# Length-8192 Hadamard transforms in two matmul passes through memory, and ten weight sums moved beside the output projection

## Chip, cores and metric

One Trainium2 chip, 8 cores, one program. Each core computes 1024 tokens (half a sequence of one of four batches) and needs nothing from the others; a core of a second half also reads the first half's tokens for its start state. The metric is the device time of the slowest core in microseconds.

## What is computed

A gated-linear-attention layer and an HBitLinear feed-forward layer, each with a layer norm before and after and a residual sum:

```python
x = x + layernorm(attn(layernorm(x)))
x = x + layernorm(ffn(layernorm(x)))

def fwht(x):          # Walsh-Hadamard over the last axis, scaled by 1/sqrt(n)
def act_quant(x):     # per token: scale = 127/max|x|; round(x*scale)/scale
def weight_quant(w):  # scale = mean|w|; clip(round(w/scale), -1, 1)*scale
def h_bitlinear(x, w):
    return einsum('bsh,oh->bso', act_quant(fwht(x)), weight_quant(w))
# hidden 2048, inner 8192
gate, up = h_bitlinear(h, w_gate), h_bitlinear(h, w_up)
return h_bitlinear(silu(gate) * up, w_down)
```

The transform before w_down is over 8192 elements, and the maximum of its result, per token, must be known before anything is quantised. mean|w| of each of the three 8192x2048 matrices must be known before its first ternary tile.

## The kernel before

Every engine's program is written out by hand over a common list of steps; semaphores join the engines. The attention half ends with the output projection, steps -32 to -1 (32 units of 16 matmuls, two token groups of 512; unit u is step u - 32). Then come 176 gate/up steps (0 to 175) and 112 down steps (176 to 287). A gate or up step takes one ternary 2048x128 weight tile and does 16 matmuls of 128x512 for each token group that the step has (`STEPS_GU`): steps 0 to 23 are gate blocks for group 0; 24 to 63 gate blocks for both; 64 to 127 up blocks, 40 for both groups and 24 for group 0 (104 step-and-group units); 128 to 175 gate and up blocks 0 to 23 for group 1, in turn. Steps 176 to 223 multiply group 0 by 48 blocks of w_down, 224 to 271 group 1, and the last 16 both. P2[g] holds the 8192x512 fp16 hidden tensor of group g, 64 rows of [128, 512].

A PSUM bank is filled by TensorE for each unit, banks 0 to 3 in turn (L1016). VectorE evacuates it (L1557 gate, L1564 up), multiplies by the sigmoid (L1541) that ScalarE made (L1906).

Weights come in 1 MB fp32 loads on SP's queue into slots `wfb` (L589, L2036), in the order of one list of jobs; each load first waits until the slot's former job is done, and the loads behind it wait with it. A job is a sum of |w| (ScalarE, L1608, in attention also VectorE), or a ternary tile: ScalarE scales to int8 (L1807), VectorE clamps into a `tq` tile (L1365) or, for an early tile of w_down, back into the slot (L1371). Tiles needed twice, and early ones, are stored by POOL's queue and read back by ScalarE's queue (L1824); ScalarE issues the copy for step s+5 at the end of its step s. `entry_table` places the sums and early tiles with a model of the time of TensorE (`pe`) and of DMA (`dma`); `jobs_of_step` says at which step ScalarE and VectorE do them, tiles three steps ahead of use.

Transforms are `XF[0]` and `XF[1]` (length 2048, groups 0 and 1) and `XF[2]` and `XF[3]` (length 8192). For length 8192, `hadamard_quad` (L965) does, in each of 16 steps, four rows of P2 with four outputs of four accumulating matmuls each, banks 4 to 6 in turn; ScalarE copies them out (L1847). VectorE's `butterfly` (L1397, L1400) joins the 16 quads in 32 pairs of add and subtract over 2048 columns. ScalarE takes absolute values (L1854), VectorE maxima (L1408), then a fold (L1414, L1416), transposes on TensorE (L976), a few small operations, a broadcast matmul (L985), then for 16 quads `quantise` (L1474, VectorE) and `widen` (L1859, ScalarE). XF[2] has its matmuls in steps 129 to 144, its quantising in 175 to 182; XF[3] in 178 to 193 and 222 to 229, by the planner in `Transform.__init__`. y tiles, `late` tiles and `XQ_DST` name slots of the same memory.

In the projection ScalarE copies each unit's bank (L1788); every second unit closes a row of four column blocks, and then VectorE's statistics, two small ScalarE operations (L1796, L1798), the residual sum and the second statistics follow, and TensorE transposes the normalised tokens (L949). Steps before -13 with an odd number hold one sum of |w| on ScalarE:

```python
            wo_copy(int(step >= WO1), step - (WO1 if step >= WO1 else WO0))
            if step < -13 and step % 2:
                sum_some(1)
```

Of the kernel before, what the change touches and what calls it, by code (L numbers as in the profile page):

```python
# [10 lines left out]
I8T = mybir.dt.int8  # L11
AF = mybir.ActivationFunctionType
# [37 lines left out]
SUMS_ATT = "av" * 5 + "v" * 14 + "a" * (10 + 8 + 40 + 10)  # L50
# [58 lines left out]
T8, T9 = FIRST_C + 1, NGU + 2  # L109
# [28 lines left out]
def entry_table():  # L138
# [40 lines left out]
    for s, (kind, oc, grps) in enumerate(STEPS_GU):  # L179
# [6 lines left out]
        pe = max(pe, dma - 8.0) + 3.45 * len(grps) + (3.6 if T8 <= s < T8 + 16 else 0.0)  # L186
# [66 lines left out]
class Transform:  # L253
# [3 lines left out]
    def __init__(self, n, nq, rot, t_had, vfree, afree, base, prep=None, lag=1):  # L257
# [52 lines left out]
        while len(self.t_qc) < nq:  # L310
# [4 lines left out]
            while len(self.t_qc) < len(self.t_q) and ab > 0 and self.t_q[len(self.t_qc)] <= t:  # L315
# [8 lines left out]


# [46 lines left out]
def build():  # L372
# [15 lines left out]
    c_hf = din("c_hf", [128, 384])  # L388
# [4 lines left out]
    tern_d = nc.dram_tensor("tern_d", [64 * 128, D], FP8, kind="Internal").ap()  # L393
    x1_d = nc.dram_tensor("x1_d", [TOK, D], BF16, kind="Internal").ap()
# [158 lines left out]
    s_hb, s_hbe = SEM("had_bank_done"), SEM("had_bank_evacuated")  # L553
    s_fw, s_ab, s_mx = SEM("butterfly_final"), SEM("abs_done"), SEM("max_taken")
# [77 lines left out]
    def tensor_program(t):  # L632
# [320 lines left out]
        def hadamard_quad(x, q):  # L953
            src = SLOTS[x.n][q]
            if q == 0:
                if x.n < 2:
                    t.wait_ge(s_hbe, x.b_hb)
                else:
                    t.wait_ge(s_gue, LAST_UNIT[x.n - 2] + 1)
            for jo in range(4):  # L960
# [7 lines left out]
                mm.then_inc(s_hb, 1)  # L968

# [18 lines left out]
        def beside(step):  # L988
            for x in XF:
# [3 lines left out]
                if step in x.had:  # L993
                    hadamard_quad(x, step - x.had[0])
                if step == x.t_col:
                    max_transposes(x)
# [73 lines left out]
    def vector_program(v):  # L1070
# [339 lines left out]

        def fold(x):
# [116 lines left out]
        def maxima(step):  # L1528
            for x in XF:
                for j in range(1, x.nq):  # L1530
                    if x.t_max[j] == step:
                        max_take(x, j)
# [316 lines left out]

# [332 lines left out]
```

## Time and profile before

| | us |
|---|---|
| median of 3 runs | 2329.52 (2326.91 to 2329.88) |
| profiled execution | 2327.28 |
| its span, slowest core | 2325.7 |
| spans of the 8 cores | 2316.4 to 2325.7 |
| TensorE busy | 2169.7 (93%) |
| VectorE busy | 1200.4 (52%) |
| ScalarE busy | 1269.1 (55%) |
| DMA read and written | 529.48 MB and 37.75 MB of HBM |

PE is TensorE (PEld its weight loads), DVE VectorE, ACT ScalarE, POOL GpSimd, SP SyncE; ACTq, SPq, POOLq are their DMA queues. Times are from the start of the span. A matmul's record is longer (379 ns) than the distance between two starts (216 ns), as they overlap. L is a line of the kernel.

### The profile page before, as it was taken

The numbers are of one execution on the slowest core, as the hardware profiler recorded it, in microseconds if no ns is written. First come the engines' busy times: TensorE is split into PE (matmuls) and PEld (weight loads), VectorE is DVE, ScalarE is ACT, GpSimd is POOL, SyncE is SP. The second block draws the span as 40 slices with busy tenths as digits, with TensorE's granted clock in tenths as the row PEclk, the third lists the DMA queues.
The fourth block names the chain that finished last, engine by engine and source line by source line (L and its number), as shares of the span: only waits on it lengthen the run. The fifth ranks groups of instructions, "written<-read, shape, count | busy, mean of one in ns | idle before, by whom it ended". The sixth has DMA issues, their size and how long they took to land.

```text
span 2325.7 us, 30890 instructions; the slowest of 8 cores (2316.4 to 2325.7 us)
## 1 busy us (share of the span) xinstructions
PE 2169.7 (93%) x10648; PEld 1011.5 (43%) x10648; DVE 1200.4 (52%) x1677; ACT 1269.1 (55%) x1340; POOL 77.0 (3%) x140
## 2 busy tenths in 40 slices
PE   4899999999799899999999999999986998999998
PEld 2444445554344344444444444444432443444443
DVE  4664143546556666444444444436677768650025
ACT  3634564434355678876765555556456854750231
POOL 1000000000000010000000000000000000000000
PEclk9999999999999999999999999999998999999999
DMA  8678799979792599998899999875577446722346
GB/s 274 223 233 249 201 246 267 230 179 230 166 236 78 180 301 301 341 339 307 305 300 306 318 306 323 288 246 184 167 239 226 158 145 225 257 77 74 108 163 217
DMA packets 92342, 535.59 MB, mean 230 GB/s; under 512 B 10845, under 2 KB 11101, under 8 KB 37918
## 3 DMA queue, kind: packets, MB, share of 16 engines
q1 hardware_dynamic: 62574, 441.23, 57.0%
q0 software_dynamic: 13488, 63.02, 12.2%
q10 hardware_dynamic: 16128, 29.37, 4.2%
q8 instruction: 89, 1.46, 0.2%
q14 instruction: 63, 0.52, 0.1%
HBM read 529.48 MB, written 37.75 MB: 244 GB/s over the span
## 4 chain that ended last, share of the span: by engine, by line
PE 71%; DVE 11%; issue 6%; DMA 6%; ACT 5%; DVEq 0%; ACTq 0%; SPq 0%; POOLq 0%
PE ps L1016 32%; PE ps L1024 13%; PE ps L965 5%; PE ps L797 4%; PE ps L818 3%; PE ps L902 2%; PE ps L763 2%; DMA wfb<-wut 2%; PE ps L688 2%; PE ps L738 2%; DVE P L1397 2%; DVE P L1474 2%; PE ps L775 1%; ACT wfb L1807 1%; DMA wq_s<-wq 1%
## 5 line engine op out<-in xcount | busy, mean ns | idle before, releaser
L1016 PE MATMUL ps<-xq,tq 128*128 128x512 bf16 x4096 | 901.1, 382 | 16.0 <-DMA tq<-tern_gu 9.4
L1016 PEld LDWEIGHTS ps<-xq,tq 128*128 128x128 fp8e4 x4096 | 402.3, 98 | 508.5 <-issue 36.4
L1807 ACT ACTIVATE wfb<-wfb,is_col 128x2048 int8<-128x2048 f32 x192 | 381.9, 1996 | 180.2 <-DMA wfb<-wut 91.9
L1608 ACT ACTIVATE wfb<-wfb 128x2048 f32<-128x2048 f32 x173 | 329.3, 1904 | 141.8 <-DMA wfb<-wdt 62.3
L1024 PE MATMUL ps<-tq,P 128*128 128x512 fp8e4 x1664 | 369.1, 382 | 18.5 <-ACT P L1818 7.4
L1365 DVE TENSOR_SCALAR tq<-wfb 128x2048 fp8e4<-128x2048 int8 x176 | 214.7, 1221 | 154.8 <-PE ps L1024 89.7
L1024 PEld LDWEIGHTS ps<-tq,P 128*128 128x128 bf16 x1664 | 163.5, 98 | 219.8 <-issue 27.7
L1564 DVE SCALAR_TENSOR_TENSOR P<-ps,s,P 128x512 f16<-128x512 f32 x128 | 96.1, 750 | 251.7 <-PE ps L1016 251.5
L1557 DVE TENSOR_TENSOR P<-ps,bc_g 128x512 f16<-128x512 f32 x128 | 88.1, 688 | 143.5 <-PE ps L1016 143.3
L1906 ACT ACTIVATE sig_scr<-P 128x512 f16<-128x512 f16 x128 | 78.5, 622 | 152.9 <-DVE P L1557 145.1
L965 PE MATMUL ps<-P,hi_t 128*128 128x512 f16 x640 | 146.1, 379 | 6.9 <-ACT P L1847 6.1
L818 PE MATMUL ps<-xT,wg_s 128*128 128x512 bf16 x512 | 120.8, 391 | 0.0
L902 PE MATMUL ps<-wo_s,P_T 128*128 128x512 bf16 x512 | 114.0, 382 | 3.5 <-DVE P_T L1209 2.1
L797 PE MATMUL ps<-wv_s,xT 128*128 128x512 bf16 x512 | 114.9, 379 | 0.9 <-DVE kq L1181 0.9
L1847 ACT ACTIVATE P<-ps 128x512 f16<-128x512 f32 x144 | 83.6, 597 | 56.5 <-PE ps L965 55.6
L965 PEld LDWEIGHTS ps<-P,hi_t 128*128 128x128 f16 x640 | 61.7, 98 | 84.8 <-issue 12.0
L1024 PE MATMUL ps<-tq,xq 128*128 128x512 fp8e4 x384 | 85.3, 379 | 0.0
L1818 ACT ACTIVATE P<-ps,deq 128x512 f16<-128x512 f32 x24 | 16.2, 686 | 116.1 <-PE ps L1024 116.1
L1854 ACT ACTIVATE P<-P 128x2048 f16<-128x2048 f16 x34 | 63.8, 1901 | 26.4 <-DVE xq L1408 16.5
L902 PEld LDWEIGHTS ps<-wo_s,P_T 128*128 128x128 bf16 x512 | 50.1, 99 | 64.3 <-issue 6.9
L1474 DVE TENSOR_TENSOR P<-P 128x2048 int8<-128x2048 f16 x34 | 76.2, 2287 | 0.4
L1541 DVE TENSOR_TENSOR P<-P,sig_scr 128x512 f16<-128x512 f16 x128 | 53.4, 417 | 44.2 <-ACT sig_scr L1906 44.2
(200 smaller groups left out, 1905.6 us busy)
## 6 DMA issues: line engine op xcount, KB each, us to landing
wfb<-wgt SPq DMA_DIRECT2D x128, 1024.0 KB, 8.7
wfb<-wut SPq DMA_DIRECT2D x128, 1024.0 KB, 10.1
wfb<-wdt SPq DMA_DIRECT2D x128, 1024.0 KB, 7.3
tq<-tern_d ACTq DMA_DIRECT2D x64, 256.0 KB, 2.6
tern_gu<-tq POOLq DMA_DIRECT2D x48, 256.0 KB, 7.9
tq<-tern_gu ACTq DMA_DIRECT2D x48, 256.0 KB, 3.9
xin<-x_pre SPq DMA_DIRECT2D x8, 1024.0 KB, 8.9
wk_f<-wk SPq DMA_DIRECT2D x8, 1024.0 KB, 16.2
```

Source lines behind the costliest of these rows:

```text
L797: mm = t.matmul(out=ps[r % 3][:, 0:512], lhsT=xT[:, j, c * 128:(c + 1) * 128], rhs=wv_s[d][:, j, :], start=(j == 0), stop=(j == 15))
L818: mm = t.matmul(out=ps[r % 3][:, 0:512], lhsT=wg_s[h % 2][:, j, oc * 128:(oc + 1) * 128], rhs=xT[:, j, half * 512:(half + 1) * 512], start ...
L902: mm = t.matmul(out=ps[u % 4][:, 0:512], lhsT=P_T[G][:, pj(G, j), ci * 128:(ci + 1) * 128], rhs=wo_s[cb][:, j, :], start=(j == 0), stop=(j ...
L965: mm = t.matmul(out=ps[4 + u % 3][:, 0:512], lhsT=hpm_t[:, neg * 128:(neg + 1) * 128], rhs=src[:, j * 512:(j + 1) * 512], start=(j == 0), ...
L1016: mm = t.matmul(out=ps[k % 4][:, 0:512], lhsT=tq[e.slot][:, j, :], rhs=xq[g][:, j, :], start=(j == 0), stop=(j == 15))
L1024: mm = t.matmul(out=ps[bank][:, 0:512], lhsT=XQ_DST[2 + g][k4][:, kk * 512 + tok * 128: kk * 512 + tok * 128 + 128], rhs=w[:, kk * 512:(kk ...
L1365: v.tensor_scalar(out=tq[e.slot][:].rearrange("p j c -> p (j c)"), in0=wfb[e.job.slot][:].bitcast(I8T)[:, 0:D], scalar1=1.0, scalar2=-1.0, ...
L1474: v.tensor_tensor(out=int8_tile(x, i).rearrange("p (j f) -> p j f", j=4), in0=S[x.idx[i]].rearrange("p (j f) -> p j f", j=4), in1=k.unsque ...
L1557: tok = own(v.tensor_tensor(out=P, in0=ps[k % 4][:, 0:512], in1=bc_g[g][:], op=OP.mult), s_gue)
L1564: own(v.scalar_tensor_tensor(out=P, in0=ps[k % 4][:, 0:512], scalar=s127[:, 1:2], in1=P, op0=OP.mult, op1=OP.mult), s_gue)
L1608: s.activation(out=w, in_=w, func=AF.Abs, accum_out=scol[:, j.col:j.col + 1]).then_inc(s_wab, 1)
L1807: s.activation(out=w.bitcast(I8T)[:, 0:D], in_=w, func=AF.Copy, scale=is_col[:, m:m + 1]).then_inc(s_wsc, 1)
```

## The change

XF[2] and XF[3] are computed as a product of two transforms. First pass, two steps after an up unit is evacuated: one matmul of the unit's [128, 512] row with the 128x128 Hadamard matrix (L965's kind), copied back in place by ScalarE. After every fourth block of a group ScalarE stores the four rows to an HBM tensor `hid`. When all are stored, eight loads bring it back with 64 consecutive elements per partition, four in each of two steps. Second pass, 16 steps, four single matmuls each, with the Kronecker product of a 64x64 Hadamard matrix and the 2x2 unit matrix; copied in place. There are no butterflies; |x| is a bitwise AND on VectorE over fp16 data read as uint16. The rows of w_down are permuted on the host to fit. The planner's model gets other constants. Sums of |w| run in every step of the projection before -13.

By the changed planner there is a first pass for each of the 104 up units of steps 64 to 127, two steps later, loads are issued in steps 131, 132 (group 0) and 179, 180 (group 1), second passes are in 133 to 148 and 181 to 196, quantising in 163 to 170 and 201 to 208. Sums of w_down end with step 158 (before: 146), eight early tiles of w_down are made (before: 16), and in steps 197 to 220 there is a new tile in each (before: in two of three).

```diff
-SUMS_ATT = "av" * 5 + "v" * 14 + "a" * (10 + 8 + 40 + 10)
+SUMS_ATT = "av" * 5 + "v" * 14 + "a" * (10 + 8 + 40 + 20)
-T8, T9 = FIRST_C + 1, NGU + 2
+LAG = 2
+LAST_1 = [FIRST_C - 1 + LAG, NGU - 1 + LAG]
...
-        pe = max(pe, dma - 8.0) + 3.45 * len(grps) + (3.6 if T8 <= s < T8 + 16 else 0.0)
+        pe = max(pe, dma - 8.0) + 3.45 * len(grps) + (
+            0.9 if LAST_1[0] + 4 <= s < LAST_1[0] + 20 else 0.0)
+        dma += 0.42 * len(grps) * (kind == "u") + 27.0 * (s == LAST_1[0] + 2)
...
+class Long:
+    def __init__(self, n, last, vfree, afree, base):
...
+        self.t_load = [last + 2 + q // 4 for q in range(nq // 2)]
+        self.had = [last + 4 + q for q in range(nq)]
+        self.t_max = [None] + [self.had[j] + 1 for j in range(1, nq)]
+        self.t_fold = max(self.t_max[-1], STEP_SUM[2]) + 1
+        self.t_col, self.t_bc = self.t_fold + 2, self.t_fold + 3
...
-    Transform(2, 16, 2, T8, lambda t: 5.8 if t < T8 + 16 else 2.7, lambda t: 2.3,
-              (48, 8, 8, 6, 4, 8)),
-    Transform(3, 16, 2, T9, lambda t: 5.8 if t < T9 + 16 else 3.1, lambda t: 2.3,
-              (112, 24, 24, 21, 5, 24))]
+    Long(2, LAST_1[0], lambda t: 2.7, lambda t: 2.3, (4, 8)),
+    Long(3, LAST_1[1], lambda t: 3.1, lambda t: 2.3, (5, 24))]
...
+        def first_pass(g, oc, k):
+            u = HB["first", g, oc]
+            t.wait_ge(s_gue, k + 1)
+            t.wait_ge(s_hbe, u - 2)
+            t.matmul(out=ps[4 + u % 3][:, 0:512], lhsT=hpm_t[:, 0:128], rhs=P2[g][:, oc, :],
+                     start=True, stop=True).then_inc(s_hb, 1)
+
+        def second_pass(g, q):
+            t.wait_ge(s_hld[q // 2], 16 * (g + 1))
+            for i in range(4):
+                u = HB["second", g, q] + i
+                t.wait_ge(s_hbe, u - 2)
+                t.matmul(out=ps[4 + u % 3][:, 0:512], lhsT=hk_t, rhs=P2[g][:, 4 * q + i, :],
+                         start=True, stop=True).then_inc(s_hb, 1)
...
+        def magnitude(x, j):
...
+            for i in ((0, 1) if j == 1 else (j,)):
...
+                w[A] = own(v.tensor_scalar(out=S[A].bitcast(U16), in0=S[i].bitcast(U16),
+                                           scalar1=0x7fff, scalar2=None, op0=OP.bitwise_and,
+                                           op1=OP.bypass))
...
+        def first_out(g, oc):
+            u = HB["first", g, oc]
+            s.wait_ge(s_hb, u + 1)
+            s.activation(out=P2[g][:, oc, :], in_=ps[4 + u % 3][:, 0:512],
+                         func=AF.Copy).then_inc(s_hbe, 1)
...
+        def save_hidden(g, q):
+            s.wait_ge(s_hbe, max(HB["first", g, 4 * q + i] for i in range(4)) + 1)
+            s.dma_start(out=hid_d[g][q * 512:(q + 1) * 512, :].rearrange("(j p) f -> p j f", p=128),
+                        in_=P2[g][:, 4 * q:4 * q + 4, :]).then_inc(s_hst[g], 16)
+
+        def load_hidden(g, q):
+            s.wait_ge(s_hst[g], 16 * 16)
+            s.dma_start(out=P2[g][:, 8 * q:8 * q + 8, :],
+                        in_=hid_d[g].rearrange("(p t) f -> p t f", t=64)[:, 8 * q:8 * q + 8, :]
+                        ).then_inc(s_hld[q], 16)
...
-            if step < -13 and step % 2:
+            if step < -13:
                 sum_some(1)
```

In ScalarE's step the order is: first_out, second_out, save_hidden, load_hidden, then the jobs, the sigmoid, widening, and the copies of tiles.

## Rows read from the trace of the kernel before

**Rows 1.** The page: busy time and share; GB/s in 40 slices.
```profile
PE 2169.7 (93%) x10648; PEld 1011.5 (43%) x10648; DVE 1200.4 (52%) x1677; ACT 1269.1 (55%) x1340; POOL 77.0 (3%) x140
...
GB/s 274 223 233 249 201 246 267 230 179 230 166 236 78 180 301 301 341 339 307 305 300 306 318 306 323 288 246 184 167 239 226 158 145 225 257 77 74 108 163 217
```
**Rows 2.** Stretches: length, busy per engine (count), PEclk, DMA share, GB/s.
```profile
1172.00:1532.00 360.00, 360.00 (x1670) 163.20 (x1669) 149.03 (x169) 200.28 (x140) 12.43 (x23) 1.00 0.93 309
1532.00:1667.00 135.00, 128.28 (x594) 57.52 (x593) 70.99 (x79) 77.17 (x111) 0.00 (x0) 1.00 0.55 190
1667.00:1797.00 130.00, 102.44 (x440) 44.08 (x439) 94.76 (x113) 74.12 (x49) 9.29 (x18) 0.93 0.66 214
1797.00:2036.00 239.00, 227.42 (x1028) 101.16 (x1029) 175.57 (x148) 157.69 (x135) 16.67 (x31) 0.97 0.60 198
```
**Rows 3.** Waits of TensorE, 1532 to 1797 us: total, times, longest.
```profile
PE ps L1016 <- DMA tq<-tern_gu: 9.4, 4, 4.9
PE ps L976 <- DVE xq L1416: 6.6, 1, 6.6
```
**Rows 4.** Timeline of ScalarE in the output projection: start, length, idle before.
```profile
642.36 1.90 ACT L1608 ACTIVATE wfb<-wfb 128x2048 f32<-128x2048 f32 x1
644.16 0.19 ACT L1608 ACTIVATION_READ_ACCUMULATOR wfb<-wfb 128x1 f32 x1
...
657.54 0.60 ACT L1788 ACTIVATE a_t<-ps 128x512 f16<-128x512 f32 x1 [2.86 <-PE ps L902]
661.28 1.91 ACT L1608 ACTIVATE wfb<-wfb 128x2048 f32<-128x2048 f32 x1 [3.14 <-DMA wfb<-wut]
...
666.30 0.20 ACT L1796 ACTIVATE rstdw<-mvw 128x1 f32<-128x1 f32 x1 [1.25 <-DVE mvw L1324]
...
667.86 1.91 ACT L1608 ACTIVATE wfb<-wfb 128x2048 f32<-128x2048 f32 x1 [1.06 <-DMA wfb<-wut]
...
676.86 1.92 ACT L1839 ACTIVATE P<-ps 128x1024 f16<-128x1024 f16 x2
```
**Rows 5.** Queues and issues, 640 to 683 us, and POOL's issue of x_res.
```profile
q1 hardware_dynamic: 655, 4.84, 33.1%
...
x_res<-x_own POOLq DMA_DIRECT2D x1, 2048.0 KB, 42.8
x_d<-x_res POOLq DMA_DIRECT2D x2, 512.0 KB, 14.4
...
639.85 0.75 POOL L1987 DMA_DIRECT2D x_res<-x_own  x1 [0.31 <-issue]
```
**Rows 6.** Groups of instructions, whole run: busy, mean ns of one, idle before.
```profile
L1847 ACT ACTIVATE P<-ps 128x512 f16<-128x512 f32 x144 | 83.6, 597 | 56.5 <-PE ps L965 55.6
L1400 DVE TENSOR_TENSOR P<-P 128x2048 f16<-128x2048 f16 x54 | 66.2, 1225 | 6.0 <-DVE P L1397 0.5
L1854 ACT ACTIVATE P<-P 128x2048 f16<-128x2048 f16 x34 | 63.8, 1901 | 26.4 <-DVE xq L1408 16.5 <-DVE P L1397 9.8
L1387 DVE TENSOR_SCALAR P<-x_res,mv,rstd 128x2048 f16<-128x2048 bf16 x8 | 6.4, 809 | 0.6
```
**Rows 7.** Timeline of VectorE and ScalarE near 1746 us, an early tile's chain.
```profile
1746.41 0.68 DVE L1557 TENSOR_TENSOR P<-ps,bc_g 128x512 f16<-128x512 f32 x1
...
1755.27 1.23 DVE L1371 TENSOR_SCALAR wfb<-wfb 128x2048 fp8e4<-128x2048 int8 x1 [2.40 <-ACT wfb L1807]
...
1747.24 0.63 ACT L1906 ACTIVATE sig_scr<-P 128x512 f16<-128x512 f16 x1 [2.08 <-DVE P L1557]
...
1753.18 1.99 ACT L1807 ACTIVATE wfb<-wfb,is_col 128x2048 int8<-128x2048 f32 x1
```
**Rows 8.** Issues to landing: 1124 to 1535 us (first), 1535 to 1664 us.
```profile
wfb<-wut SPq DMA_DIRECT2D x64, 1024.0 KB, 9.9
...
wfb<-wdt SPq DMA_DIRECT2D x17, 1024.0 KB, 5.4
tq<-tern_gu ACTq DMA_DIRECT2D x19, 256.0 KB, 3.2
```
**Rows 9.** Groups of VectorE, 1788 to 1860 us: quantising.
```profile
L1474 DVE TENSOR_TENSOR P<-P 128x2048 int8<-128x2048 f16 x13 | 29.2, 2286 | 0.1
```
**Rows 10.** Waits of TensorE, 1797 to 2075 us: total, times, longest.
```profile
PE ps L1024 <- ACT P L1818: 7.4, 1, 7.4
```

More of the change, by code:

```diff
@@ L331, with pass_table @@
               ([-12, -8, -4, 0], [-1, -1, 1, 2], [1, 2, 3, 4])),
-    Transform(2, 16, 2, T8, lambda t: 5.8 if t < T8 + 16 else 2.7, lambda t: 2.3,
-              (48, 8, 8, 6, 4, 8)),
-    Transform(3, 16, 2, T9, lambda t: 5.8 if t < T9 + 16 else 3.1, lambda t: 2.3,
-              (112, 24, 24, 21, 5, 24))]
+    Long(2, LAST_1[0], lambda t: 2.7, lambda t: 2.3, (4, 8)),
+    Long(3, LAST_1[1], lambda t: 3.1, lambda t: 2.3, (5, 24))]
+def pass_table():
+    first, saves, unit, done = {}, {}, {}, {}
+    for s, (kind, oc, grps) in enumerate(STEPS_GU):
+        for g in grps if kind == "u" else ():
+            first.setdefault(s + LAG, []).append((g, oc))
+            done[g, oc // 4] = s + LAG + 1
+    for (g, q), s in sorted(done.items(), key=lambda x: (x[1], x[0])):
+        saves.setdefault(s, []).append((g, q))
+    u = 48
+    for s in range(NSTEP):
+        for g, oc in first.get(s, ()):
+            unit["first", g, oc] = u
+            u += 1
+        for x in XF[2:]:
+            if s in x.had:
+                unit["second", x.n - 2, s - x.had[0]] = u
+                u += 4
+    return first, saves, unit
+FIRST_AT, SAVE_AT, HB = pass_table()
 assert XF[0].t_end <= 0 and XF[1].t_end < FIRST_1 and STEP_SUM[1] > XF[1].t_bc + 2
@@ L553, in build @@
     s_hb, s_hbe = SEM("had_bank_done"), SEM("had_bank_evacuated")
+    s_hst = [SEM(f"hidden_stored{g}") for g in range(NG)]
+    s_hld = [SEM(f"hidden_loaded{q}") for q in range(8)]
     s_fw, s_ab, s_mx = SEM("butterfly_final"), SEM("abs_done"), SEM("max_taken")
@@ L988, in beside @@
         def beside(step):
+            for g, oc in FIRST_AT.get(step, ()):
+                first_pass(g, oc, [k for k, gg in UNITS[step - LAG] if gg == g][0])
             for x in XF:
@@ L1531, in maxima @@
                     if x.t_max[j] == step:
-                        max_take(x, j)
+                        (max_take if x.n < 2 else magnitude)(x, j)
         pending = []
@@ L1861, in beside_first @@
         def beside_first(step):
+            for g, oc in FIRST_AT.get(step, ()):
+                first_out(g, oc)
             for x in XF:
@@ L1868, in beside_first @@
                         transposed(x, c)
-                if step in x.had:
+                if step in x.had and x.n < 2:
                     hadamard_out(x, step - x.had[0])
+                elif step in x.had:
+                    second_out(x.n - 2, step - x.had[0])
+            for g, q in SAVE_AT.get(step, ()):
+                save_hidden(g, q)
+            for x in XF[2:]:
+                for q, at in enumerate(x.t_load):
+                    if at == step:
+                        load_hidden(x.n - 2, q)
         def beside_last(step):
```

67 lines of the change are left out of this document (50 added, 17 removed).

## The prediction

> **What bounds the kernel now.** I read first the busy times of the whole run, then the same by stretch, then who waited for whom inside the stretches that the change touches. TensorE is the engine to watch: 93% busy [rows 1]. The order of its work is fixed by hand, so a stretch can be cut at a step by counting matmuls. In steps 64 to 127 its busy time equals the 360 us of the stretch, with 1670 matmuls, 0.216 us each, so 3.45 us for the 16 of a step and group [rows 2]. Nothing that another engine does there counts until it makes TensorE wait. Three other stretches are not so full: steps 128 to 148 (128.3 of 135 us), 149 to 175 (102.4 of 130) and 176 to 223 (227.4 of 239) [rows 2]. Their waits have many small causes: copied weight tiles that land late, 9.4 us, the maximum's fold, 6.6 us [rows 3]. DMA engines are busy for 93% in steps 64 to 127, at 309 GB/s [rows 2], which I take as near what eight cores can draw at once.
>
> **Output projection (steps -32 to -13).** ScalarE gets 19 sums there instead of 9, one behind every copy of a PSUM bank. A sum is 1.90 us and 0.19 us to read the accumulator [rows 4], so work alone would fit into a 3.45 us step. Its load does not. Three slots are filled before; the fourth load can be issued when the first sum ends (644 us), and the row shows when such a load is there: 661.28 us, after a wait of 3.14 us; the next at 667.86 us [rows 4]. Two casting loads take the time: x_res, issued at 639.85 us, lands 42.8 us later, and in these 43 us SP's queue moved only 4.84 MB, 9 us a MB [rows 5]. Today only every second step asks for a tile, so TensorE is hardly touched. After the change the copy for unit 4 comes behind the fourth sum, at 663.5 us, and unit 8 of TensorE waits for it, where it started when unit 7 was done, at 657.5 [rows 4]: 6 us. Units 9 to 11 follow the loads at 670, 677 and 683 us in place of 661 to 668. From there ScalarE carries, for two units, two sums (4.2), two copies (1.1), one transposed tile (1.9) and 0.8 of rstd with its wait of 1.25 us for VectorE [rows 4]: 9.3 us, where the matmuls and transposes need 7.8. Four such pairs add 6 more. I take +25 us. Bounds: +3 if loads come sooner than the rows say, +32 with TensorE's clock at its lower level (1.2 GHz) after the gaps, as in the stretch of 149 to 175, where it was granted 0.93 [rows 2].
>
> **Steps 64 to 127.** One first-pass matmul for each of the 104 up units: 104 x 0.216 = +22.5 us, on a full TensorE, with nothing to hide them. ScalarE gets 104 copies of 0.60 us [rows 6] and loses 13 sums (38 to 25, by the planner's own arithmetic), so it has room. Stores of 13.6 MB replace 13 loads of 1.05 MB: the same volume in 22 us more. I put that at nothing; the cover is the 7% of DMA time that is left, and a rival has the case in which it is gone.
>
> **Steps 128 to 148.** Out: 256 Hadamard matmuls (55.3 us). In: 64 second-pass matmuls (13.8) and 9 first-pass ones. Work alone would be 21 x 3.45 + 15.7 = 88 us, against 135 now [rows 2]. Four things eat the gain, I think.
> First, the banks: there are three, so the fourth matmul of a quad waits until ScalarE has copied the first. Today four matmuls share one bank, 0.86 us, which covers a copy of 0.60. After a gate step ScalarE first waits for VectorE's evacuation (0.68) and does the sigmoid (0.63) [rows 7], then the copies: I get 11.8 us for a pair of steps where the matmuls need 8.8. Eight pairs: +24 us.
> Second, the load of the hidden tensor waits for its last store (6 us or so, as the queues are nearly empty; 512 KB of x1 took 14.4 us when they were full [rows 5]), then the first megabyte must land: +2.
> Third, the planner gives slot 2 to two sums in a row (w_down blocks 41 and 42, steps 132 and 133). SP issues in order, so the next four loads start only after sum 41, together, against eight 1 MB loads on ScalarE's queue. A load takes 5.4 us by itself here and 9.9 in the full stretch [rows 8]; ScalarE waits some 8 us for block 42 and TensorE with it: +6.
> Fourth, the copied tile for step 137 is issued by ScalarE behind those eight loads, on the same queue. Loads of one queue land one after another (661.28 and 667.86 us [rows 4]). With half of some 340 GB/s, the most that a slice of the run shows [rows 1], 8.6 MB need 45 to 50 us from about 7 us into step 130; TensorE is there after 43 us: +14 us.
> With smaller ones this makes 134 us, as long as before: -2.
> The Trainium skill (DMA: Bandwidth & Descriptors, Queues, rings and completion order) says that a DMA engine takes turns between the queues that have work, and that within one queue descriptors start in order. By that rule the fourth item holds; if small copies could pass, the sum would be 14 us lower. No row here shows it for ScalarE's queue.
>
> **Steps 149 to 175.** VectorE loses the butterflies (a 2048-wide operation is 1.22 us, 54 in this form alone) and ScalarE the 32 absolute values of 1.90 us [rows 6]. The new magnitude is done by step 149, so 149 to 162 run full: 51.8 us. The bitwise operation is in no row; between 0.81 (the fp16 tensor_scalar) and 2.29 us [rows 6, 9] it is off the path at either end. But quantising moves from steps 175-182, where VectorE evacuates nothing, to 163-170, two quads a step, beside six early tiles. Their chain is in today's rows with absolute values in place of widening: evacuation 0.68, sigmoid 0.63, two operations, scale 1.99, clamp 1.23, and VectorE idle for 2.40 us until the scale [rows 7]. Now two quantisations (4.4 us) stand between clamp and the next evacuation [rows 9]. A pair is 22.1 us with two early tiles and 17.8 with one: 22.1 + 17.8 + 17.8 + 17.6 = 75 us for eight steps of 28.5, less what TensorE may be ahead: +37 us. Lower bound, VectorE's busy time alone: four quantisations 8.9 [rows 9], two evacuations 1.4, one and a half clamps 1.8 [rows 7], 12.1 us a pair; 4 x 12.1 - 28.5 - 9 = +11. The rest, 46 us of work, is full; 3 us for the clock. 138 us against 130: +8.
>
> **Steps 176 to 223.** Work: 165.6 + 14.2 = 180 us. Added: 16 quads x 0.5 us for the banks (8), the first load (2), the copy for step 185 behind the second set of eight loads (lands 48 us after step 178, wanted at 32: 16), the evacuation before step 208 behind quantising and scaling (9, today 7.4 [rows 10]) and clock (3): 218 against 239 [rows 2]: -21.
>
> **Sum.** 25 + 22.5 - 2 + 8 - 21 = +32.5 us. The profiled execution took 2327.3 us (span 2325.7), 2.2 under the median of 2329.5. 2327.3 + 32.5 = 2360. A measurement of this kernel can tell about 0.2% (4.7 us) from no change.
>
> **Rivals.**
> A, TensorE stays the bound, faster. Loads of both queues keep up and the pairs of steps run by busy time: projection +10, steps 64 to 127 +22.5, steps 128 to 175 are 184 of work, 24 for the banks and 11 for quantising, 219 against 265 (-46), steps 176 to 223 are 180 + 8 + 9 = 197 against 239 (-42): -55, 2272 us. For it: 256 matmuls go for certain and TensorE is the full engine; DMA is at 0.55 to 0.66 in these stretches. Against: TensorE already waited there with less in its way [rows 3, 10]. It decides by the hidden loads: eight of them and the copy behind them within 30 us from step 131, which takes 300 GB/s for ScalarE's queue alone, so little from SP's.
> B, no queueing behind the hidden loads: 14 and 16 us less, 2330. For it: a copied tile takes 3.2 us when it is quiet [rows 8]. Against: they are issued behind 8 MB.
> C, the stores make steps 64 to 127 bound by DMA: 13,300 rows of 1 KB. If a row costs as much engine time as a 2 KB one, 13.6 MB take 88 us at 309 GB/s in place of 44; the 13 sums give back 44, and the stretch is 22 longer: +22, 2382.
> D, it only trades: the projection costs 3 and quantising 11, all else as forecast: 48 less, 2312. Against: the loads and the chain are today's [rows 4, 7].
>
> **How the numbers follow.** Forecast 0.47 (2340 to 2380), A 0.22, D 0.10, B 0.11, C 0.10. A and D are faster, B is split evenly over the three signs: faster 0.35, within 0.2% 0.04, slower 0.61. The range leaves out the better half of A and the end of C: 2275 to 2390.
>
> **What would show it.** Right: gaps of TensorE of several us from 657 us on with ScalarE waiting for wfb; steps 64 to 127 22 us longer and still full; 11 to 12 us a pair after step 133; one wait of over 10 us for a tq copy near step 137 and again near 185; the quantising steps at 18 to 22 us a pair. Wrong: a projection as long as before, tq copies that land in under 10 us after the eight loads, or a stretch 149-175 under 110 us; with two of these it is case A.

## The result and the profile after

The changed kernel takes 2404.98 us (median) against 2329.76 us for the kernel before in the same comparison: ratio 1.0315 [1.0302, 1.0329]. That is 75 us longer (73 by the ratio), where the prediction said 32.5, and it lies beyond the 2390 at which its range ended. The profiled execution is 2404.0 us, its span 2402.4. In some executions the cores of one die run at a lower granted clock for no reason of the kernel; ratios leave these out, and for the one run below where most were of that kind (e4) the two undisturbed executions stand.

The page after (busy time and share, then GB/s in 40 slices; compare [rows 1]):

```profile
PE 2141.8 (89%) x10392; PEld 990.6 (41%) x10392; DVE 1069.8 (45%) x1581; ACT 1262.7 (53%) x1436; POOL 78.3 (3%) x140
...
GB/s 278 237 235 243 195 252 250 217 178 231 158 272 144 142 307 310 337 299 322 315 256 295 300 293 298 223 269 308 198 205 108 280 233 239 270 193 78 107 158 210
```

TensorE does 256 matmuls fewer and VectorE works 131 us less, and yet the span grows by 77: the time is in TensorE's idle share, 7% before (156 us), 11% now (261). Stretches after, cut at the same steps as [rows 2] (length, busy per engine with count, PEclk, DMA share, GB/s). They are the projection, steps 64 to 127, 128 to 148, 149 to 162, 163 to 175, 176 to 184, 185 to 196, 197 to 223:

```profile
626.00:803.00 177.00, 141.80 (x683) 64.86 (x684) 94.82 (x168) 95.28 (x132) 5.02 (x9) 0.92 0.60 174
...
1206.00:1587.00 381.00, 381.00 (x1767) 172.78 (x1766) 148.90 (x168) 220.00 (x213) 12.43 (x23) 1.00 0.85 282
1587.00:1726.00 139.00, 103.34 (x412) 41.38 (x411) 42.79 (x58) 77.68 (x121) 0.00 (x0) 0.89 0.74 249
1726.00:1778.00 52.00, 51.66 (x242) 23.54 (x241) 21.14 (x44) 21.62 (x27) 0.00 (x0) 1.00 0.78 249
1778.00:1871.00 93.00, 53.58 (x216) 22.61 (x214) 54.96 (x43) 49.62 (x35) 4.32 (x8) 0.82 0.34 114
1871.00:1946.00 75.00, 41.81 (x167) 16.94 (x166) 19.00 (x19) 27.00 (x30) 4.32 (x8) 0.80 0.93 325
1946.00:2006.00 60.00, 55.17 (x238) 23.10 (x237) 30.02 (x32) 41.15 (x57) 3.78 (x7) 0.96 0.51 155
2006.00:2116.00 110.00, 96.59 (x437) 42.61 (x436) 73.62 (x63) 78.85 (x47) 14.87 (x25) 0.95 0.86 287
```

The same by the starts of steps (the first matmul of each, by count), beside the prediction (us; the slowest core of each trace):

| stretch | before | after | change | predicted |
|---|---|---|---|---|
| projection | 147.3 | 176.4 | +29.1 | +25 |
| steps 0 to 63 | 400.2 | 403.2 | +3.0 | 0 |
| 64 to 127 | 359.1 | 381.1 | +22.0 | +22.5 |
| 128 to 148 | 135.5 | 139.1 | +3.6 | -2 |
| 149 to 175 | 129.8 | 144.8 | +15.0 | +8 |
| 176 to 223 | 239.5 | 245.4 | +5.9 | -21 |

Ahead of the projection and from step 224 on it is +1.3 and -3.2. Who TensorE waited for: first in the projection, then in steps 128 to 148 (where [rows 3] begin), 163 to 175 and 176 to 223 (compare [rows 10]); total, times, longest:

```profile
PE ps L1006 <- DVE P L1460: 14.6, 4, 11.5
PE ps L959 <- ACT a_t L1876: 12.3, 4, 5.6
```
```profile
PE ps L1036 <- ACT P L1941: 18.6, 8, 6.9
PE ps L1089 <- DMA tq<-tern_gu: 9.2, 1, 9.2
PE ps L1036 <- ACT P L1948: 3.6, 8, 0.7
PE ps L1036 <- DMA P<-hid: 3.5, 1, 3.5
```
```profile
PE ps L1028 <- DVE P L1652: 39.4, 4, 13.7
```
```profile
PE ps L1097 <- DMA tq<-tern_d: 14.4, 1, 14.4
PE ps L1036 <- DMA P<-hid: 11.5, 1, 11.5
PE ps L1097 <- ACT xq L1906: 10.8, 1, 10.8
PE ps L1036 <- ACT P L1948: 6.5, 15, 0.8
PE ps L1097 <- DVE P L1652: 5.7, 1, 5.7
PE ps L1097 <- DVE tq L1438: 2.6, 3, 1.9
```

A stretch can now be balanced. A matmul is 0.216 us at the full clock [rows 2]. Steps 176 to 223 hold 842 matmuls, 181.9 us; their busy time is 41.81 + 55.17 + 96.59 = 193.6, so the lower clock costs 11.7; the waits are 51.5. That makes 245.1 of 245.4 us. The same for steps 128 to 148: 89.0 of work, 14.3 for the clock, 34.9 of waits. For 149 to 175: 98.9, 6.3 and 39.7.

ScalarE around the last store of group 1 (timeline: start, length, idle time before and its releaser; ACTq is the issue of a DMA). The times in brackets are what to read:

```profile
1874.71 2.00 ACT L1895 ACTIVATE wfb<-wfb,small 128x2048 int8<-128x2048 f32 x1 [8.42 <-DMA wfb<-wdt]
...
1882.49 0.33 ACTq L1912 DMA_DIRECT2D tq<-tern_d  x1
1883.20 0.38 ACTq L1953 DMA_DIRECT2D hid<-P  x1
1886.45 2.00 ACT L1895 ACTIVATE wfb<-wfb,small 128x2048 int8<-128x2048 f32 x1 [2.08 <-DMA wfb<-wdt]
1902.89 4.49 ACTq L1958 DMA_DIRECT2D P<-hid  x8
1907.53 2.00 ACT L1895 ACTIVATE wfb<-wfb,small 128x2048 int8<-128x2048 f32 x1 [19.08 <-issue]
```

ScalarE reaches the eight loads at step 179 and stands in front of them until 1902.8, when the store issued at 1883.2 is in memory. Of the 19.08 us in which it neither scales a weight tile nor issues a copied one, 14.4 are this wait (from 1888.45) and 4.6 the issuing of the eight loads. The first of these reaches TensorE at 1908.7. The queues in these 21 us, 1882 to 1903 (packets, MB, share; then issues: size, median us to landing):

```profile
q1 hardware_dynamic: 715, 5.20, 64.3%
...
q10 hardware_dynamic: 690, 0.81, 10.6%
...
hid<-P ACTq DMA_DIRECT2D x1, 512.0 KB, 19.6
tq<-tern_d ACTq DMA_DIRECT2D x1, 256.0 KB, 9.9
```

SyncE's queue (q1) and ScalarE's (q10) moved about as many packets, 715 and 690, but 5.20 and 0.81 MB. The store is 512 of these packets, 1 KB each. The counts of the whole 21 us hide that the store's rows come late and that SyncE's queue runs out of work at the end. While both had work, 1890 to 1898 us:

```profile
q1 hardware_dynamic: 318, 2.34, 74.8%
...
q10 hardware_dynamic: 316, 0.32, 11.2%
```

### The profile page after: what moved, and what is told of

Same layout as the page of the kernel before. It is cut to its first block, busy times and chain, and to the rows that moved or that the text cites. A ratio compares the mean times of both kernels' runs of the same rounds, so it can differ in the third digit from the quotient of the medians.

```text
span 2402.4 us, 30660 instructions; the slowest of 8 cores (2379.1 to 2402.4 us)
## 1 busy us (share of the span) xinstructions
PE 2141.8 (89%) x10392; PEld 990.6 (41%) x10392; DVE 1069.8 (45%) x1581; ACT 1262.7 (53%) x1436; POOL 78.3 (3%) x140
## 4 chain that ended last, share of the span: by engine, by line
PE 67%; DMA 13%; DVE 7%; ACT 6%; issue 6%; ACTq 1%; DVEq 0%; SPq 0%; POOLq 0%
PE ps L1089 32%; PE ps L1097 13%; PE ps L854 4%; DMA wfb<-wut 4%; PE ps L875 3%; PE ps L820 2%; DMA tq<-tern_gu 2%; PE ps L959 2%; PE ps L795 2%; PE ps L745 2%; DMA tq<-tern_d 2%; ACT wfb L1895 2%; PE ps L832 2%; DMA wfb<-wdt 1%; DVE xq L1562 1%
## 5 line engine op out<-in xcount | busy, mean ns | idle before, releaser
L1097 PE MATMUL ps<-tq,P 128*128 128x512 fp8e4 x2048 | 454.2, 384 | 33.5 <-DMA tq<-tern_d 14.4
L1895 ACT ACTIVATE wfb<-wfb,small 128x2048 int8<-128x2048 f32 x192 | 381.8, 1996 | 131.9 <-DMA wfb<-wdt 60.7
L1097 PEld LDWEIGHTS ps<-tq,P 128*128 128x128 bf16 x2048 | 201.1, 99 | 281.0 <-issue 48.0
L1652 DVE SCALAR_TENSOR_TENSOR P<-ps,small,P 128x512 f16<-128x512 f32 x128 | 95.9, 751 | 285.5 <-PE ps L1089 285.4
L1941 ACT ACTIVATE P<-ps 128x512 f16<-128x512 f32 x128 | 71.7, 594 | 144.7 <-PE ps L1028 144.3
L959 PE MATMUL ps<-wo_s,P_T 128*128 128x512 bf16 x512 | 120.1, 395 | 16.0 <-ACT a_t L1876 12.3
L1906 ACT ACTIVATE xq<-ps,deq 128x512 f16<-128x512 f32 x32 | 21.6, 686 | 156.1 <-PE ps L1097 156.1
L1948 ACT ACTIVATE P<-ps 128x512 f16<-128x512 f32 x128 | 66.0, 605 | 49.3 <-PE ps L1036 49.2
L1036 PE MATMUL ps<-P,hi_t 128*128 128x512 f16 x128 | 41.1, 394 | 44.4 <-ACT P L1941 18.6
L1028 PE MATMUL ps<-P,hi_t 128*128 128x512 f16 x128 | 43.1, 387 | 39.4 <-DVE P L1652 39.4
L875 PEld LDWEIGHTS ps<-xT,wg_s 128*128 128x128 bf16 x512 | 50.3, 100 | 57.3 <-issue 5.5
L854 PEld LDWEIGHTS ps<-wv_s,xT 128*128 128x128 bf16 x512 | 49.9, 98 | 56.0 <-issue 1.4
L1847 ACT ACTIVATE P_T<-ps,cf_t 128x512 bf16<-128x512 f32 x32 | 22.0, 686 | 95.8 <-PE ps L875 95.7
```

The lines of the kernel that those rows point to most:

```text
L854: mm = t.matmul(out=ps[r % 3][:, 0:512], lhsT=xT[:, j, c * 128:(c + 1) * 128], rhs=wv_s[d][:, j, :], start=(j == 0), stop=(j == 15))
L875: mm = t.matmul(out=ps[r % 3][:, 0:512], lhsT=wg_s[h % 2][:, j, oc * 128:(oc + 1) * 128], rhs=xT[:, j, half * 512:(half + 1) * 512], start ...
L959: mm = t.matmul(out=ps[u % 4][:, 0:512], lhsT=P_T[G][:, pj(G, j), ci * 128:(ci + 1) * 128], rhs=wo_s[cb][:, j, :], start=(j == 0), stop=(j ...
L1097: mm = t.matmul(out=ps[bank][:, 0:512], lhsT=XQ_DST[2 + g][k4][:, kk * 512 + tok * 128: kk * 512 + tok * 128 + 128], rhs=w[:, kk * 512:(kk ...
L1652: own(v.scalar_tensor_tensor(out=P, in0=ps[k % 4][:, 0:512], scalar=s127[:, 1:2], in1=P, op0=OP.mult, op1=OP.mult), s_gue)
L1895: s.activation(out=w.bitcast(I8T)[:, 0:D], in_=w, func=AF.Copy, scale=is_col[:, m:m + 1]).then_inc(s_wsc, 1)
```

## The experiments

Twelve kernels, in groups on one chip each: e1 to e4, e5 to e7, e8 to e10, e11 and e12. Each ratio is to the kernel before on the same chip. Where a run is said to be so many us under the changed kernel, that is the difference of two medians from different chips; the ratios, which take the chip out, make it less: e1 19 us, e3 17, e4 28, e5 3.5, e6 75.

**e1: the ten added sums later.** Where ScalarE has only pairs of the normalised tokens behind it, the sums of even steps go to steps -16 to -9.

```diff
-            if step == -12:
+            if -14 < step < -9:
                 sum_some(1)
...
-            if step < -13:
+            if step < -9 and (step % 2 or step > -17) or step == -9:
                 sum_some(1)
```

> The changed kernel with the same 20 sums in the projection, but the ten added ones moved from the even steps -32 to -18 to the steps -16 to -9, behind the casting loads. Theory 1 (the projection's 29 us are ScalarE waiting for weight loads that share the DMA engines with the two casts): step 0 comes 15 to 25 us earlier than in the changed kernel (802.8 us there), everything behind it as before, total 2404 - 20 = 2384 us. Rival (the sums cost ScalarE time wherever they are, or the delay is only handed on): step 0 at most 5 us earlier, or the total unchanged, 2400 or more.

2382.25 us, 1.0235 [1.0216, 1.0253], 23 us under the changed kernel. The projection is 157.4 us instead of 176.4. TensorE's waits there (compare those above, 12.3 for a_t):

```profile
PE ps L1006 <- DVE P L1460: 5.3, 3, 2.7
PE ps L1045 <- DVE P L1504: 5.1, 1, 5.1
```

The wait for ScalarE's bank copy is gone. As many sums and loads stand beside the projection as in the changed kernel, so it was the time at which they were asked for that cost two thirds of the 29 us. The edit moves the loads away from the casting loads [rows 5] and takes the sums out of ScalarE's work on the first pairs of tokens at once; which of the two gave how much was not separated.

**e2: the kernel before with the ten sums alone.** The step condition `and step % 2` is dropped and SUMS_ATT ends in 20 instead of 10; no regrouping.

> The kernel before with only the ten sums of |w| beside the projection (20 in place of 10; its planner then ends the w_down sums at step 137 instead of 146 and makes 16 early tiles sooner). Theory 1: the projection is 29 us longer as in the changed kernel, the rest up to 5 us shorter: 2330 + 27 = 2357 us. Rival (the sums are harmless alone and the projection is longer for another reason): 2330 to 2336.

2350.24 us, 1.0099 [1.0081, 1.0117]: +21 by the medians, +23 by the ratio, between theory and rival. The projection takes 176.3 us as in the changed kernel, +29; the steps behind it take 7 to 8 less. In them steps 149 to 175 take 117.1 us where they took 129.8, and the others some us more: the last sum of w_down now lies in step 137, and the early tiles come sooner. So of the 75 us the sums bring 21 and the regrouping, with them in place, 54 (23 and 50 by the ratios).

**e3: one quad a step in the quantising of group 0** (steps 163 to 178 instead of 163 to 170).

```diff
-            while len(self.t_q) < nq and vb > 0 and (len(self.t_q) < 4 or
...
+        step = 1 if n == 2 else 2
+        self.t_q = [self.t_bc + q // step for q in range(nq)]
+        self.t_qc = list(self.t_q)
```

> The changed kernel with group 0 quantised one quad a step (steps 163 to 178) instead of two (163 to 170). Theory 1 (the +32 us of steps 163 to 170 come from two quantisations that stand in VectorE's queue before each evacuation of TensorE's bank, in a chain with ScalarE's widening and the early tiles): steps 163 to 176 take 93.1 us in the changed kernel and 60 to 70 here, total 2375 to 2382. Rival (the work is too much for VectorE and ScalarE whatever its order): 85 us or more, total within 8 us of 2404.

2384.61 us, 1.0244 [1.0228, 1.026]. Steps 163 to 175 take 74.6 us instead of 93.1, between theory (60 to 70) and rival (85). The one wait that was there before, now:

```profile
PE ps L1018 <- DVE P L1642: 23.5, 6, 8.7
```

39.4 us became 23.5: one quad instead of two ahead of each evacuation took 16 us of the wait. The rest stays with one quad a step; that it is the chain of evacuation, sigmoid, scale and clamp is read from the order of work, and no run takes that apart.

**e4: the eight hidden loads one a step**, for both groups.

```diff
-        self.t_load = [last + 2 + q // 4 for q in range(nq // 2)]
+        self.t_load = [last + 2 + q for q in range(nq // 2)]
```

> The changed kernel with the eight loads of the hidden tensor issued one a step (131 to 138, 179 to 186) instead of four in each of two steps. The bytes are the same. Theory 1 (the copied tiles of steps 137 and 185 wait 9.2 and 14.4 us because they stand behind all eight loads on ScalarE's queue): both waits fall under 3 us, steps 133 to 149 and 176 to 197 get shorter by 15 to 22 us in all, total 2383 to 2390. Rival (DMA volume in these stretches is the limit, the order is not): the waits move to other tiles or to the hidden loads, total within 5 us of 2404.

2371.4 and 2372.7 us, so 33 under the changed kernel, more than expected. Steps 128 to 148 take 125.0 us (139.1 in the changed kernel), steps 176 to 223 228.2 (245.4). Waits of TensorE in steps 128 to 148, then in steps 176 to 223:

```profile
PE ps L1036 <- DMA P<-hid: 2.9, 1, 2.9
PE ps L1089 <- DMA tq<-tern_gu: 1.6, 1, 1.6
```
```profile
PE ps L1036 <- DMA P<-hid: 13.3, 1, 13.3
PE ps L1097 <- ACT xq L1906: 10.8, 1, 10.8
```

Of the two waits for a copied tile behind 8 MB of loads one fell from 9.2 to 1.6 us and the other (14.4) is gone, with nothing else altered but the place of the loads in one queue. P<-hid stays.

**e5: the stores in rows of 4 KB.**

```diff
-            s.dma_start(out=hid_d[g][q * 512:(q + 1) * 512, :].rearrange("(j p) f -> p j f", p=128),
+            s.dma_start(out=hid_d[g][q * 512:(q + 1) * 512, :].rearrange("(p j) f -> p j f", p=128),
```

> The changed kernel with one thing other: each store of the regrouping writes rows of 4 KB (a partition holds four neighbouring rows) instead of four rows of 1 KB. The 60.83 MB of the queue stay, its packets fall; the hidden rows then stand in another order in memory, so the output is not the reference's, while every instruction of the engines is the same. Theory (packets of 1 KB share the DMA engines with SyncE's 8 KB packets by turns, so a 512 KB store in 4096 packets is slow to land beside weight loads): the last store of group 1, which took 19.6 us from issue to landing, lands in under 10 us, TensorE's wait for P<-hid near step 181 falls from 11.5 to about 2 us, and the kernel takes 2392 to 2398 us instead of 2405. Rival (the volume of the writes, or the memory, sets the landing; the packets do not): the store still takes 15 to 20 us, the wait stays at 9 to 12 us, 2402 to 2407 us.

2399.3 us, 1.03 [1.0281, 1.0318]: 6 less, between the two; as the interval overlaps that of the changed kernel, a gain in time is not shown. What the run shows is the landing. The expectation counts 4096 packets a store; it is 512. Queues in the same 21 us:

```profile
q1 hardware_dynamic: 706, 5.15, 72.8%
q10 hardware_dynamic: 338, 1.20, 16.1%
...
hid<-P ACTq DMA_DIRECT2D x1, 512.0 KB, 14.5
tq<-tern_d ACTq DMA_DIRECT2D x1, 256.0 KB, 10.5
```

In both kernels a copied tile was issued 0.7 us ahead of the store, on the same queue, and landed after 9.9 and 10.5 us. The store was down 10.4 us behind it in the changed kernel and 4.7 us behind it here. Read so, 9.2 of the 19.6 us are the tile ahead in the queue, and the other 10.4 depend on the number of packets. An estimate supports it, worked out from the two views of 21 us: if each of the 16 DMA engines takes one row of the store and one of SyncE's queue in turn, 32 rows an engine of 0.05 us, each beside one of 0.30 us, take 11 us, and in e5 8 rows of 0.16 us beside 0.35 us take 4; measured 10.4 and 4.7. The wait for P<-hid hardly moved, 11.5 to 11.1 us: the store landed sooner, and the first load then took 9.4 us instead of 5.8.

**e6: e1, one quad a step in both groups, and e4 together.**

> The changed kernel with three edits at once: the ten added sums after the pairs of the projection (as in e1), one quad a step in the quantising of both hidden groups (as in e3, there for group 0 alone), the eight hidden loads of each group one a step (as in e4). Theory (the costs lie in different stretches and add): 2405 - 22 - 20 - 33 = 2330 us, some 5 less if group 1 gains from one quad a step too, so 2322 to 2337, within 0.3% of the kernel before. Rival (the parts overlap: the idle DMA queue that one edit opens is what another lived on, or a wait is handed on to the next stage): 2340 to 2365 us.

2323.95 us, 0.9991 [0.9965, 1.0017]: no difference from the kernel before that can be told, 81 us under the changed one. The three costs add. By stretch (projection, 128 to 148, 149 to 175, 176 to 223) it takes 152.5, 127.9, 126.1 and 218.2 us; the single edits had 157.4 (e1), 125.0 (e4), 126.2 (e3) and 228.2 (e4). The 10 us less in the last go with the one part that no single edit had, group 1 at one quad a step.

**e7: e6 with 15 sums beside the projection and other prices for the planner.**

```diff
-SUMS_ATT = "av" * 5 + "v" * 14 + "a" * (10 + 8 + 40 + 20)
+SUMS_ATT = "av" * 5 + "v" * 14 + "a" * (10 + 8 + 40 + 15)
...
-            0.9 if LAST_1[0] + 4 <= s < LAST_1[0] + 20 else 0.0)
-        dma += 0.42 * len(grps) * (kind == "u") + 27.0 * (s == LAST_1[0] + 2)
+            2.0 if LAST_1[0] + 4 <= s < LAST_1[0] + 20 else 0.0)
+        dma += 0.42 * len(grps) * (kind == "u") + 2.6 * (LAST_1[0] + 2 <= s < LAST_1[0] + 10)
```

> e6 with two further edits: 15 instead of 20 sums of |w| beside the projection, and the planner told the second pass's true price on ScalarE (2.0 instead of 0.9 us a step: its four bank copies are 2.9 us a step in the trace) and the hidden loads' true place on the DMA queue (2.6 us a step over eight steps instead of 27 at once). Theory: five sums fewer in the projection give back 5 x 1.95 = 10 us of ScalarE there, of which the stage gets 3 to 8 after e1's order; beside the second pass early weight absolutes move out of ScalarE's full steps: 5 to 12 us less than e6 in all. Rival (the sums that go back to the gate and up steps end four steps later, the quantising of group 0 starts later and has less room before the first down step): the projection gains and steps 149 to 176 lose as much or more, e6 or slower.

2303.75 us, 0.9892 [0.9874, 0.991]: 20 under e6, more than expected. The projection is 151 us, only 1 less than in e6 where 3 to 8 were expected; steps 128 to 148 take 120 instead of 128, and steps 149 to 175 115 instead of 126. Which of the two edits gave what was not separated. (Four bank copies of a step take 2.0 to 2.1 us in the trace of the changed kernel, not the 2.9 of the expectation.) One long wait is left in the stretch of 176 on; the next is 3.3 us:

```profile
PE ps L1025 <- DMA P<-hid: 18.3, 1, 18.3
```

**e8: the second pass of group 1 three steps later** in the changed kernel, the loads where they were.

```diff
-        self.had = [last + 4 + q for q in range(nq)]
+        self.had = [last + (4 if n == 2 else 7) + q for q in range(nq)]
```

> The changed kernel with the second pass of group 1 three steps later (184 to 199 instead of 181 to 196; its maxima, fold and quantising move with it, to 204 to 211, first used at step 224; the loads stay where they are). Theory (at step 181 TensorE stands for the time from the last store's issue to the first load's landing, because only two steps lie between): the 11.5 us of P<-hid go to under 2, nothing takes their place, 2391 to 2396 us. Rival (what fills the window is ScalarE and the DMA engines, so the wait moves on, to the tiles tq<-tern_d at step 185, to the bank copies or to the xq evacuation at step 208): 2400 to 2407 us.

2402.34 us, 1.033 [1.0315, 1.0346], not to be told from the changed kernel: my theory fell, the rival held. Waits of TensorE in steps 176 to 223:

```profile
PE ps L1097 <- DMA tq<-tern_d: 22.0, 1, 22.0
PE ps L1097 <- DVE tq L1438: 13.5, 4, 9.3
PE ps L1097 <- ACT xq L1906: 7.3, 1, 7.3
```

P<-hid is not waited for any more, as meant, and its 11.5 us stand at the copied tile (14.4 to 22.0) and at the clamp (2.6 to 13.5) instead. TensorE's wait had only been the first to show. ScalarE stood for 19.0 us as before:

```profile
1900.95 2.00 ACT L1895 ACTIVATE wfb<-wfb,small 128x2048 int8<-128x2048 f32 x1 [19.01 <-issue]
```

**e9: the same three steps in e7.**

> e7 with the second pass of group 1 three steps later, as in e8. e7's trace has one wait of 18.3 us for P<-hid, from step 181 on. Theory: three steps of some 4.3 us lie under it, so 11 to 14 us go and 4 to 7 stay: 2289 to 2293 us, 1.6% below the kernel before. Rival (as for e8): 2300 to 2306 us.

2300.95 us, 0.9891 [0.9876, 0.9906]: 3 less than e7, within the rival's range. The 18.3 us of P<-hid are gone, and of what took their place the largest is one wait of 10.1 for the clamp.

**e10: the kernel before with one quad a step** in its quantising (an early return in the transform's planner that sets `t_q` and `t_qc` to `t_bc + q`).

> The kernel before, with one quad a step in the quantising of both hidden groups (steps 175 to 190 and 222 to 237) instead of two a step. It asks how much of the gain of e3, e6 and e7 has nothing to do with the regrouping. Theory (two quads a step cost TensorE its evacuations in the kernel before too, where 171 to 185 takes 103.6 us, 39.7 of them in 171 to 176): 2312 to 2322 us. Rival (before, the quantising lies mostly in down steps, which need quad i at step 176 + i and evacuate nothing, so that the spreading gives nothing there and the last quads come later): 2326 to 2336 us.

2318.28 us, 0.9961 [0.9945, 0.9977], as the theory had it: this edit gives 9 us without any regrouping.

**e11: group 1's loads four steps later, its second pass six**, in the changed kernel, so that ScalarE comes to the loads' wait after the store has had time to land.

```diff
-        self.t_load = [last + 2 + q // 4 for q in range(nq // 2)]
-        self.had = [last + 4 + q for q in range(nq)]
+        self.t_load = [last + (2 if n == 2 else 6) + q // 4 for q in range(nq // 2)]
+        self.had = [last + (4 if n == 2 else 10) + q for q in range(nq)]
```

> The changed kernel with the eight loads of group 1 four steps later (183 and 184 instead of 179 and 180, four a step still) and its second pass six steps later (187 to 202). Theory (what costs the time is ScalarE standing at the loads' wait for the last store, 19.1 us in the changed kernel, with the weight scales and the loads of the w_down tiles behind it; later steps for TensorE alone, as in e8, only handed the wait to these tiles, 22.0 + 9.3 us): by step 183 the store has landed, ScalarE stands under 4 us, P<-hid is not waited for, and tq<-tern_d keeps some 5 to 10 us for the 8 MB of loads in its queue; steps 176 to 223 take 15 to 25 us less, 2380 to 2390 us. Rival (the DMA engines are full there, 0.93 of their time, and whatever waits, waits for bytes): 2398 to 2406 us.

2390.2 us, 1.0251 [1.0221, 1.0281]: 15 less than the changed kernel by the ratio, the theory's worse end. ScalarE still stood, for 12.3 us on the slowest core (2.8 of them issuing four loads): the steps run ahead when nothing holds them, and the store, issued at 1877.2, took 26.5 us. Waits of TensorE there (steps 176 to 223), with P<-hid gone:

```profile
PE ps L1097 <- DMA tq<-tern_d: 20.9, 3, 12.4
PE ps L1097 <- DVE tq L1438: 11.6, 7, 4.3
```

So a later place in the list took 7 us off ScalarE's stand, where 15 were hoped for; the store's landing is not a fixed number of steps.

**e12: the same in e7**, one load a step from step 183 on.

> e7 with the same for group 1: its eight loads from step 183 on, one a step, its second pass from 187 to 202, its quantising from 207 to 222. In e9 ScalarE stood 11.5 us at the wait for the last store. Theory: these and e7's 18.3 us of P<-hid go, 2285 to 2295 us. Rival (it comes to what e9 gave, since the 58 us of steps 176 to 184 are ScalarE's and VectorE's work on the quads): 2298 to 2304 us.

2300.26 us, 0.9869 [0.9837, 0.9901], the rival's range: against e7 and e9, whose comparisons are on other chips, it can't be told apart. Here ScalarE did not stand (the store landed in 19.2 us, the first load was issued 20.6 us after it), P<-hid kept 3.0 us, and the largest wait was for the bank copies:

```profile
PE ps L1025 <- ACT P L1937: 17.5, 16, 4.5
```

## Why the prediction was right and wrong

**Projection, +25 against +29.1: right in kind, a little small.** The stall began at unit 8 as forecast. ScalarE's sums after (timeline, compare [rows 4]):

```profile
661.76 1.91 ACT L1696 ACTIVATE wfb<-wfb 128x2048 f32<-128x2048 f32 x1 [11.73 <-DMA wfb<-wut]
...
669.02 1.91 ACT L1696 ACTIVATE wfb<-wfb 128x2048 f32<-128x2048 f32 x1 [4.77 <-DMA wfb<-wut]
...
675.80 1.91 ACT L1696 ACTIVATE wfb<-wfb 128x2048 f32<-128x2048 f32 x1 [4.30 <-DMA wfb<-wut]
...
682.21 1.91 ACT L1696 ACTIVATE wfb<-wfb 128x2048 f32<-128x2048 f32 x1 [3.92 <-DMA wfb<-wut]
```

The prediction had the loads at 661, 670, 677 and 683 us, and unit 11 starts 17.2 us later than before, 684.8 against 667.6 (forecast 15). What it put at 6 us for the pairs was more, with 11.5 us in one wait for VectorE. Its own terms make 15 + 6 = 21; the other 4 of its 25 have no source in it, so part of the closeness is luck. e2 confirms the term as a whole, +29 with the sums alone, and e1 that two thirds hang on when they are asked for.

**Steps 64 to 127, +22.5 against +22.0: right.** TensorE was busy for the whole stretch again, with 97 recorded matmuls more. Rival C is dead there: the stores cost nothing, and the DMA share fell from 0.93 to 0.85. Its mechanism, a 1 KB row that costs as much engine time as a larger one, is not in the trace either: between 1882 and 1903 us the 690 packets of ScalarE's queue, 1.2 KB on average, took 10.6% of the 16 engines' time, 0.05 us each, and SyncE's 715, of 7.3 KB, took 64.3%, 0.30 us each. Small rows cost the store something else, its turns (below).

**Steps 128 to 148, -2 against +3.6: right as a sum, with two errors that nearly cancel.** The waits for banks were 22.2 us (18.6 + 3.6), of which 6.9 are the one behind slot 2, whose late load held ScalarE for 9.4 us (forecast 6), and 15.3 the rest (24). The first load cost 3.5 (2), the copied tile 9.2 (14): 34.9 us, where 46 were forecast. The clock, which had no term here, cost 14.3. That the sum came within 6 us is luck.
The Trainium skill (DMA: Bandwidth & Descriptors, Queues, rings and completion order) was brought in for the fourth item, that descriptors of one queue start in order. The trace agrees: all that ScalarE issued in this stretch landed in the order of issue; the tile issued at 1608.3 us landed at 1652.9, 3.2 us after the last of the eight loads ahead of it, and TensorE waited 9.2 us for it. The copies took a median of 20.9 us (3.2 us in [rows 8]). In e4 it was still 17.1, as they still had loads ahead of them, but fewer by the time a tile was wanted, and the wait was 1.6.

**Steps 149 to 175, +8 against +15: right in kind.** The quantising chain was to cost 37 us and cost 39.4, and e3, with half the quads a step, brought it to 23.5. Even the pairs came out: they were to take 22.1, 17.8 and 17.8 us, and the four waits end 22.2, 17.7 and 17.8 us apart. (Two quantisations are 4.6 us by [rows 9], where the prediction wrote 4.4.) Of the 7 us missed 2.4 are this chain, 3.3 the clock (6.3, forecast 3), and the rest work.

**Steps 176 to 223, -21 against +5.9: the step that failed**, by 27 of the 44 us that the sum missed. By its terms:

| term | predicted | measured |
|---|---|---|
| work at full clock | 180 | 181.9 |
| banks | 8 | 6.5 |
| the first load after the last store | 2 | 11.5 |
| copied tile at step 185 | 16 | 14.4 |
| evacuation before step 208 | 9 | 10.8 |
| first pass behind the evacuation at step 176, late clamps | 0 | 8.3 |
| lower clock | 3 | 11.7 |

The first error was one of scale. The store was given 6 us "as the queues are nearly empty". They were for group 0, whose last three stores took a median of 5.4 us. For group 1 they were not: between 1871 and 1946 us the DMA share was 0.93, the store waited behind a copied tile, and it took 19.6 us. The prediction had used the condition of one stretch in the other. The second error was one of place: it priced TensorE's wait alone. What stood was ScalarE's instruction stream, 19 us of it, 14.4 for the store, and e8 showed that the wait then only changes its name.
For the store's own half, the equal counts of packets while both queues had work (318 and 316) are what an engine gives that takes turns. The Trainium skill (DMA: Bandwidth & Descriptors, Queues, rings and completion order) says that a DMA engine goes round the queues that have work, and drains a packet of several descriptors from one before it switches. The trace agrees on the turns, and e5, with a quarter of the rows, had 4.7 us where it was 10.4. What the profile counts as a packet is one row here, and no run here shows how many rows go in one turn.

**The clock, 6 against 32 us: the term mis-sized most of all.** From the balance above, 14.3 + 6.3 + 11.7 = 32.3 us over steps 128 to 223; the same sum over [rows 2] gives 0 + 7.4 + 5.4 = 12.8 before. PEclk is 0.89, 0.82 and 0.80 in the stretches with waits of 9 to 14 us, some of their matmuls at the lower level (1.2 GHz), and 1.00 in the two where TensorE does not wait. The prediction counted waits and hardly what follows them. The experiments that took waits away got a part of this back with them: e4 has 101 us of waits instead of 126 and 27.1 us for the clock, e6 23.2.

**The rivals.** A, TensorE bound and faster, needed the hidden loads to keep up and the quantising to cost 11 us; they did not (9.2 and 14.4 us for the tiles behind them), and it cost 39.4. B, no queueing behind the hidden loads, was wrong by these two waits. Its price, 14 and 16 us, is near what e4 gave, 28 to 33, of which the two waits are 22 and the clock 5. D, that it only trades, was wrong in both its terms: the projection cost 29, and the chain of the quantising 39.4.

**What stays open.** The balance shows how long the clock was low, not which wait brought it down. Whether SyncE's weight loads, had they been held back around the last store, would have let it land in 5 us was not tried. Nor was e7 split into its two edits, and no kernel has the planner's 15 sums, placed as in e7, without the regrouping. The 3.0 us of steps 0 to 63 had no term; as these steps take 399.3 us in e1 and 399.8 in e3, they are no more than traces differ by.

**A version that beats both.** e9 runs at 0.9891 of the kernel before. On the same chip e10 is the kernel before with the quantising spread as in e9, at 2318.28 us; e9 is 17 us (0.75%) below that. That is not yet the worth of the two-pass transform, for the kernel before could take the added sums as well. An estimate from two traces: placed as in e7 they cost 4 us in the projection (151.2 against 147.2), and behind it e2, with 20 of them, was 7 us faster, so some 3 of the 17 us may be theirs. That the two-pass transform pays, after its loads, sums and quantising are placed for it, is likely by this and not shown.

## To carry to other kernels

A transfer that an engine's instruction stream waits for can cost twice, as here: the reader's wait, and everything that is queued behind the waiting instruction on the engine that issues the reader's load. Price the landing from rows of the stretch in which it will run, with what is ahead of it on its queue, and spread large loads so that small urgent ones fit between them. When work is taken from a full engine and waits are put in its place, add to each wait of several us what the lower clock takes afterwards: here 32 us beside 126 us of waits, 19.5 us more than in the same steps before.

## What the runs showed that was not expected

- A 512 KB store in 1 KB rows landed in 5.4 us (median) in one stretch and 19.6 us in another, some 290 us later; in 4 KB rows in 14.5 us; in e11, in 1 KB rows again, in 26.5 us.
- Two queues that both had work moved 318 and 316 packets in 8 us, 2.34 and 0.32 MB; a packet of 1 KB took some 0.05 us of an engine and one of 7.3 KB 0.30 us, so the small rows cost turns and not engine time.
- The stores of 13.6 MB in 1 KB rows beside a stretch of 282 GB/s cost TensorE nothing (381.00 us busy of 381.00).
- The lower clock took 32.3 us of TensorE's time in the 529 us of steps 128 to 223, against 12.8 us in the same steps before, which held 350 recorded matmuls more.
